# A graph layer's projection on one core: each engine's order shifted by a step, and opening statistics in two halves

**Profiler page.** One profiled execution on the slowest core, in us unless ns is written; L12 is line 12 of the kernel. 1 busy time (PEld: TensorE's weight loads), 2 busy tenths in 40 slices (PEclk: granted clock), 3 DMA queues, 4 the chain that ended last, 5 costly groups with the idle time before them and its releaser, 6 DMA issues. The chain is left out here.

```text
span 899.2 us, 14512 instructions
## 1 busy us (share of the span) xinstructions
PE 755.3 (84%) x5083; PEld 343.8 (38%) x5083; DVE 562.8 (63%) x909; ACT 466.5 (52%) x939; POOL 545.3 (61%) x379
## 2 busy tenths in 40 slices
PE   3566764899999999999999999999865854999996
PEld 1445552122222222222222222222213754988885
DVE  4955621877777777677777777777314572555563
ACT  2454441266767666666667666666740113444432
POOL 3655554187888878787878878787863302233332
PEclk9699987599999999999999999999986657999998
DMA  9767224111121212111111212120105426666660
GB/s 339 279 191 229 67 84 139 36 54 55 34 78 32 80 32 62 50 50 43 53 59 34 79 32 68 43 61 29 46 10 149 134 48 231 215 245 248 251 233 26
DMA packets 64695, 95.07 MB, mean 106 GB/s; under 512 B 11884, under 2 KB 51760, under 8 KB 62448
## 3 DMA queue, kind: packets, MB, share of 16 engines
q1 hardware_dynamic: 61680, 86.00, 28.8%
q0 software_dynamic: 2944, 8.14, 3.2%
HBM read 55.24 MB, written 15.61 MB: 79 GB/s over the span
## 5 line engine op out<-in xcount | busy, mean ns | idle before, releaser
L705 ACT ACTIVATE p_ring<-ps_e 128x512 f32<-128x512 f32 x512 | 285.3, 600 | 188.5 <-PE ps_e L659 186.3
L722 DVE TENSOR_REDUCE max_part<-ps_m 128x1 f32<-128x1024 f32 x256 | 308.9, 1219 | 115.9 <-PE ps_m L598 114.9
L575 POOL TENSOR_TENSOR pair_sum<-p_ring 128x1024 f32<-128x1024 f32 x128 | 298.7, 2353 | 113.5 <-PE ps_d L629 94.3
L659 PE MATMUL ps_e<-q_st,k_st 98*128 98x512 f16 x512 | 197.8, 388 | 22.1 <-ACT p_ring L705 15.1
L598 PE MATMUL ps_m<-k_st,q_st 96*128 96x512 f16 x512 | 200.1, 398 | 13.0 <-DMA q_st<-qh_scratch 10.6
L659 PEld LDWEIGHTS ps_e<-q_st,k_st 98*128 98x128 f16 x512 | 49.0, 97 | 251.6 <-ACT p_ring L705 165.5
L616 PE MATMUL ps_o<-p_ring,v_all 128*32 128x512 f32 x1024 | 136.4, 605 | 1.0 <-ACT p_ring L705 1.0
L1250 ACT ACTIVATE hid<-ps_h,b_b 128x128 f32<-128x128 f32 x184 | 52.7, 370 | 72.0 <-DVE b_b L1268 49.9
L1163 POOL DMA_INDIRECT out<-out_b,to_row x23 | 25.4, 1104 | 95.0 <-DVE out_b L1292 93.4
L629 PE MATMUL ps_d<-pair_sum,ones_b 128*32 128x512 f32 x512 | 67.5, 599 | 2.3 <-POOL pair_sum L575 2.3
L598 PEld LDWEIGHTS ps_m<-k_st,q_st 96*128 96x128 f16 x512 | 50.0, 100 | 43.0 <-DVE max_part L722 13.7
(11 more groups left out here) (190 smaller groups left out, 1014.0 us busy)
## 6 DMA issues: line engine op xcount, KB each, us to landing
adj_b<-in_adj SPq DMA_DIRECT2D x16, 1024.0 KB, 6.1
stage<-in_W SPq DMA_DIRECT2D x32, 512.0 KB, 3.8
w1h_b<-w1h SPq DMA_DIRECT2D x23, 512.0 KB, 3.5
w1l_b<-w1l SPq DMA_DIRECT2D x23, 512.0 KB, 4.5
k_st<-kh_scratch SPq DMA_DIRECT2D x24, 128.0 KB, 2.6
q_st<-qh_scratch SPq DMA_DIRECT2D x96, 32.0 KB, 2.4
x_all<-in_x SPq DMA_DIRECT2D x4, 512.0 KB, 5.4
kh_scratch<-qk SPq DMA_DIRECT2D x32, 64.0 KB, 2.1
```

The costliest lines, as they stand in the source:

```text
L575: nc.gpsimd.tensor_tensor(pair_sum[:, g % 2, :, :], tiles[:, 0:2, :], tiles[:, 2:4, :], ALU.add).then_inc(pairs_added, 1)
L659: nc.tensor.matmul(ps_e[j % 2][:, :], k_st[0:QM, head % 2, j * P:(j + 1) * P], q_st[0:QM, c, :], start=True, stop=True).then_inc(scores_do ...
L705: nc.scalar.activation(p_ring[:, n % RING, j % KG, :], ps_e[j % 2][:, :], ACT.Exp, scale=SCALE / MS).then_inc(probs_ready, 1)
L722: nc.vector.tensor_reduce(max_part[:, i:i + 1], ps_m[i % 2][:, :, :].rearrange("p a k -> p (a k)"), AX.X, ALU.max).then_inc(pair_max, 1)
```

**Starting point.**

| | before |
|---|---|
| time, median of 3 runs | 903.13 us (901.34 to 904.37) |
| the profiled execution's own time | 900.99 us |
| its span | 899.2 us |
| PE busy | 755.3 us (84%) |
| DVE busy | 562.8 us (63%) |
| POOL busy | 545.3 us (61%) |
| ACT busy | 466.5 us (52%) |
| granted TensorE clock, mean | 0.925 |

**Computes.**

```python
# x: (2048, 256) f32, adj: (2048, 2048) int32 of 0 and 1; _layernorm without gain or bias
def _L0_gnn_ref(node_feats, adj_matrix, w_self, w_neigh):
    s = adj_f @ node_feats[:, 0]
    has_neigh = jnp.sum(adj_matrix, axis=1) > 0
    s = jnp.where(has_neigh, s, jnp.zeros_like(s))
    neigh_term = s[:, None] * jnp.sum(w_neigh, axis=1)[None, :]
    return jax.nn.relu(node_feats @ w_self.T + neigh_term)

x = x + _L0_gnn_ref(_layernorm(x), adj, w_self, w_neigh)
# then y = _layernorm(x): q, k, v = y @ Wq + bq, y @ Wk + bk, y @ Wv + bv (8 heads of 32),
# softmax attention over 2048 tokens, @ Wo + bo, a layer norm with gain and bias,
# and of 8 experts (256 -> 1024 -> 256, gelu) the one with the highest gate; x = x + that
```

**Change tried.** In every engine's program of the projection the step of some operations changes. PE multiplies tile t in step t, behind the turn of tile t + 1, where it multiplied tile t + 1. Of a pair's four chunks of keys and queries the first comes a step earlier than the other three, and chunks stand ahead of the pair's second turn or values; values come a step later than the second turn. ACT's keeps follow the same order. POOL's second normalisation stands ahead of the splits. At the opening the statistics, the power and the scaling of the first column are done for tiles 0 to 7 and 8 to 15 separately. The diff without SyncE's loop and the head of POOL's split, which take their chunks from kept_at in the same way:

```diff
-        def chunks_at(t, lag):
-
-            p, c = divmod(t - lag, 2)
-            return [(p, 2 * c), (p, 2 * c + 1)] if 0 <= p < PAIRS else []
+        def made_at(t):
+
+            p, odd = divmod(t - 4, 2)
+            chunks = (0,) if odd == 0 else (1, 2, 3)
+            return [(p, c) for c in chunks] if 0 <= p < PAIRS else []
+
+        def kept_at(t):
+
+            p, odd = divmod(t - 5, 2)
+            return [NCH * p + 2 * odd, NCH * p + 2 * odd + 1] if 0 <= p < PAIRS else []
...
-            pool.wait_ge(x_var, 1)
-            nc.gpsimd.tensor_tensor(rstd[:, :], rstd[:, :], T["minus_half"][:, :], ALU.pow).then_inc(x_rstd, 1)
-            pool.wait_ge(x_scaled, 1)
+            for h in range(2):
+                part = slice(h * NH, (h + 1) * NH)
+                pool.wait_ge(x_var, h + 1)
+                nc.gpsimd.tensor_tensor(rstd[:, part], rstd[:, part], T["minus_half"][:, part],
+                                        ALU.pow).then_inc(x_rstd, 1)
+            pool.wait_ge(x_scaled, 2)
             normalise(0)
             normalise(1)
             for t in range(NT + 5):
                 if t + 2 < NT:
                     normalise(t + 2)
-                for p, c in chunks_at(t, 5):
-                    split(p, c)
-                if t % 2 == 0 and 2 <= t <= NT:
-                    second_norm(t // 2 - 1)
+                p, odd = divmod(t - 3, 2)
+                if odd == 0 and 0 <= p < PAIRS:
+                    second_norm(p)
+                for n in kept_at(t):
+                    split(n)
...
+            for h in range(2):
+                part = slice(h * NH, (h + 1) * NH)
+                for t in range(h * NH, (h + 1) * NH):
+                    if t % GT == 0:
+                        dve.wait_ge(x_in[t // GT], 16)
+                    nc.vector.bn_stats(stats[:, t, :], x_all[:, t, :]).then_inc(chain, 1)
+                    link.n += 1
+                dve.wait_ge(chain, link.base + link.n)
+                link(nc.vector.tensor_tensor(mean[:, part], stats[:, part, 1], stats[:, part, 4], ALU.add))
+                link(nc.vector.tensor_scalar(mean[:, part], mean[:, part], 0.5, None, ALU.mult))
+                link(nc.vector.tensor_tensor(half[:, part], stats[:, part, 1], mean[:, part], ALU.subtract))
+                link(nc.vector.tensor_tensor(half[:, part], half[:, part], half[:, part], ALU.mult))
+                link(nc.vector.tensor_tensor(rstd[:, part], stats[:, part, 2], stats[:, part, 5], ALU.add))
+                link(nc.vector.scalar_tensor_tensor(rstd[:, part], rstd[:, part], 1.0 / D, half[:, part], ALU.mult, ALU.add))
+                nc.vector.tensor_scalar(rstd[:, part], rstd[:, part], EPS, None, ALU.add).then_inc(x_var, 1)
+                if h == 0:
+                    dve.wait_ge(w_in["wn"], 16)
+                    link(nc.vector.tensor_reduce(wn_col[:, :], wn[:, :, :], AX.X, ALU.add))
+                    dve.wait_ge(consts, 3)
+                    nc.vector.tensor_tensor(wn_diag[:, :, :], ident[:, :].unsqueeze(1).to_broadcast([P, KC, P]),
+                                            wn_col[:, :].unsqueeze(2).to_broadcast([P, KC, P]),
+                                            ALU.mult).then_inc(wn_diag_s, 1)
+            for h in range(2):
+                part = slice(h * NH, (h + 1) * NH)
+                dve.wait_ge(x_rstd, h + 1)
+                link(nc.vector.tensor_tensor(col0[:, part], x_all[:, part, 0], mean[:, part], ALU.subtract))
+                link(nc.vector.tensor_tensor(col0[:, part], col0[:, part], rstd[:, part], ALU.mult))
+                for g in range(h * NG // 2, (h + 1) * NG // 2):
+                    tiles_g = slice(g * GT, (g + 1) * GT)
+                    nc.vector.tensor_tensor(diag[:, tiles_g, :], ident[:, :].unsqueeze(1).to_broadcast([P, GT, P]),
+                                            col0[:, tiles_g].unsqueeze(2).to_broadcast([P, GT, P]),
+                                            ALU.mult).then_inc(xn0_diag, 1)
+                nc.vector.scalar_tensor_tensor(nmr[:, part], mean[:, part], -1.0, rstd[:, part], ALU.mult,
+                                               ALU.mult).then_inc(x_scaled, 1)
...
+                pe.wait_ge(xn2t_kept, p + 1)
...
             turn(0)
-            own(0)
             for t in range(NT + 4):
                 if t + 1 < NT:
                     turn(t + 1)
-                if t % 2 and 3 <= t <= NT + 1:
-                    second((t - 3) // 2)
-                if t + 1 < NT:
-                    own(t + 1)
-                if t % 2 and 3 <= t <= NT + 1:
-                    values((t - 3) // 2)
-                for p, c in chunks_at(t, 4):
+                if t < NT:
+                    own(t)
+                for p, c in made_at(t):
                     queries_keys(p, c)
+                p, odd = divmod(t - 3, 2)
+                if odd == 0 and 0 <= p < PAIRS:
+                    second(p)
+                if odd and 0 <= p < PAIRS:
+                    values(p)
...
+            act.wait_ge(spread_out, N_SPREAD + 2)
             keep_xn(0)
-            act.wait_ge(spread_out, N_SPREAD + 2)
             for t in range(NT + 4):
                 if t < NT:
                     count(t)
                 if t + 1 < NT:
                     keep_xn(t + 1)
-                if t % 2 and 3 <= t <= NT + 1:
-                    keep_xn2((t - 3) // 2)
-                    keep_values((t - 3) // 2)
-                for p, c in chunks_at(t, 4):
+                for p, c in made_at(t):
                     keep_qk(p, c)
+                p, odd = divmod(t - 3, 2)
+                if odd == 0 and 0 <= p < PAIRS:
+                    keep_xn2(p)
+                if odd and 0 <= p < PAIRS:
+                    keep_values(p)
```

More of the change, by code:

```diff
@@ L81, in phase_project @@
     KEPT = 4
+    NH = NT // 2
     with ExitStack() as ctx:
@@ L166, in _ @@
                     load_adj(t + RING)
-                for p, c in chunks_at(t, 5):
-                    n = NCH * p + c
+                for n in kept_at(t):
+                    p, c = divmod(n, NCH)
                     w, half_d = CHUNKS[c]
@@ L200, in second_norm, with split @@
                                             ALU.add, ALU.mult).then_inc(xn2_ready, 1)
-            def split(p, c):
-                n = NCH * p + c
+            def split(n):
                 pool.wait_ge(qk32_ready, n + 1)
```

**Effect.** New time over old: 0.9669, so faster.

The changed kernel takes 875.53 us, the median of 4 runs (872.20 to 876.14), against 903.75 us (901.34 to 907.38) of the kernel before beside it. The ratio is 0.9669, with a 95% interval of 0.9627 to 0.9712: 28.2 us faster, 13 us more than the 15 us that were forecast (9 and 7, less 0.7). The profiled executions differ by 24.9 us (900.99 and 876.14), as that of the kernel before is one of its shorter ones.

A forecast was written before the change was run, and what follows sets the result against it. It took the alternation of ACT and PE to set the pace, with no engine full, and POOL together with DVE as next limit. 903.1 - 9 (steady part) - 7 (tail) + 0.7 (opening) = 888 us, between 880 and 896.

The forecast's parts named there:

- 9 and 7, less 0.7: Forecast gains of about 9 us in the projection's steady part and 7 us in its tail, less 0.7 us in the opening.
- the alternation of ACT and PE: Steady projection: PE's product waits 2.51 us for ACT's keep, ACT's next count waits behind that product; this sets the pace.
- the price of the steady part: Projection's steady part: about 13 us for a pair, 1.6 us less, over five or six pairs, about 9 us.
- POOL and the row sums are the next limit: Steady projection after the change: POOL together with DVE limits, at 12.3 us for a pair, expected as about 13.
- the hold: POOL held by DVE's row sum: POOL's 8.81 us less about 1.3 of holding, plus two sums of 2.39 us.
- a sixth pair of the forecast: Steady part was counted as five or six pairs, each 1.6 us shorter.
- The tail: Last tile's variance to the next phase's first load: POOL gets splits earlier, 24.2 us becomes 17, about 7 less.
- The opening: Projection's start: costs a little, about 0.7 us later.
- the first diagonal: Opening: it stands behind both halves' statistics and seven more small DVE operations, about 0.7 us later.
- power of 2.94 us: Opening: the single power of 2.94 us comes in two halves after the change.
- The strongest way to the other side: POOL's second normalisation ahead of splits and denser sums make an equally long loop, opening loses 2 to 3: 906 us; slower 0.03.

**Why the prediction was right in its direction and wrong in its size.**

The main cause of the 28.2 us is that two operations no longer stand, in an engine's fixed order, where they wait for another engine and hold finished work behind them. The first is PE's product of a tile, which stood right behind the turn whose result ACT had still to keep. With the product alone a step later the kernel took 888.55 us against 903.18, 14.6 us less. In the one profile of each, the sixth to the sixteenth row sum drew together by 8.3 us (68.73 to 60.40), and some 3 us came from a higher granted clock at the projection's end. The second is the second turn of a pair, which waits for POOL's second normalisation and held two ready chunks of keys and queries. With those chunks moved ahead of it and of the values as well, the kernel took 879.89 us, 8.7 us less again (the kernel before stood at 903.18 and 903.47 us beside the two), and PE's wait for the second normalisation fell from 13.0 to 5.9 us. The changed kernel is at 875.53 us. The last 4.4 us were not tried apart: they may lie in the chunks' split into one and three, POOL's order or the opening, and part of them in the clock, as one group of eight products behind the last row sum took 3.78 us in the profile of the 879.89 us kernel and takes 1.89 in the changed one. The values' own step is worth nothing that shows: with the values put back beside the second turn the time was 875.89 us.

Point by point:

- That the alternation of ACT and PE set the pace was right. PE had waited 21.0 us for ACT's kept tile between 42 and 105 us; that wait is gone. With the product put back into its old place in the changed kernel it was 26.1 us between 42 and 106 us, and the time 888.32 us.
- The step that failed is the price of the steady part. The forecast took 1.6 us off a pair and 9 us in all, since it put POOL's work and two whole row sums in series, 12.3 us, and rounded that up to 13. Measured, five pairs went from 13.75 to 11.08 us each, 2.7 us off a pair and 13.3 us in all, with POOL busy 53.28 of 55.42 us, or 10.7 us a pair.
- That POOL and the row sums are the next limit was right, and the 12.3 us were too high in the hold. A row sum does hold POOL: a cast beside one took 2.51 us where it takes 0.40, a subtraction 2.60 where it takes 0.67. Each of the ten sums between 42.15 and 97.57 us lengthened one operation of POOL by 1.9 to 2.1 us, not by the 2.39 us that were charged. With 2.0 us the forecast's own sum, 7.5 us of POOL's work and two holds, gives 11.5 us, against 11.08 measured, and the rounding up to 13 was a margin without a reason. The Trainium skill, in the section "SBUF: two separate sides" of the page SBUF — State Buffer, describes the port pair that VectorE and GpSimd share as an exclusive lock: a VectorE operation with two inputs in SBUF and a GpSimd operation that reads SBUF keep each other out, and the one that starts first has the pair for its whole length. The trace agrees: the cast that began at 60.28, just after a sum at 60.26, ended at 62.79, 0.25 us after the sum.
- The stretch from the last row sum to the last variance had no term of its own; a sixth pair of the forecast would give it 1.6 us at most. It went from 12.80 us to 8.38: before, the last count on ACT ran from 119.82 us, 8.6 us behind the start of its row sum at 111.19, and now it starts 4.0 us behind it (101.58 and 97.57).
- The tail, from the last variance to the next phase, came out in size, and about half of that is luck: 24.21 us became 17.17, against 17 forecast. That POOL gets its splits earlier holds: it was idle for 12.3 us of the tail before (24.21 less 11.96) and is for 5.3 us now (17.17 less 11.90). But the last two groups of eight products for the values took 3.66 and 3.50 us at a low granted clock before, and 1.89 us each now: 3.4 us that the forecast did not have. With the product alone moved these took 1.98 and 1.99 us and the tail was 20.45 us, so the new order itself gave about 3.3 us (20.45 to 17.17), where 7 were forecast.
- The opening cost nothing that shows: 0.7 us later was forecast, and the first row sum started 0.3 us earlier. In three other kernels with the changed opening it started between 22.77 and 23.63 us, and in three with the old one between 22.46 and 22.99, so this is no more than scatter. The step that was off is the first diagonal, which was to come 0.7 us later and started at 15.68 us in place of 15.71. The first power, 1.67 us, was over at 11.04, while DVE waited for w_neigh and summed it, and so no power of 2.94 us stood ahead of the diagonal any more. That paid for the small operations that were added.
- The strongest way to the other side, a new loop through POOL's second normalisation ahead of the splits, did not come so. The second normalisation stood ahead of the same splits in the kernel before; in the sequence of all steps it only changed places with the normalisation of the next tile. A wait for it does appear now and then, without the splits, and POOL's new order does not make it: with the product alone moved and POOL's order as before, PE waited 13.0 us for it between 42 and 106 us, and 8.6 in the changed kernel. In the longest gap between two row sums of the changed kernel, 9.44 us, the second normalisation is held by a sum, PE's second turn waits for it, ACT's keep for that, and the count and the next finish for ACT:

```profile
82.19 2.29 DVE L285 CUSTOM_DVE_ANT_0 junk_v<-adj_b,xn 128x2048 f32<-128x2048 int32 x1
...
82.36 3.08 POOL L206 TENSOR_SCALAR xn_all<-x_all,minus_mean,rs 128x256 f32<-128x256 f32 x2
...
85.50 1.11 PE L356 MATMUL ps_y<-ident,xn_all 128*128 128x128 f32 x4 [4.84 <-POOL xn_all L206]
...
86.65 0.60 ACT L428 ACTIVATE xn_t<-ps_y 128x512 f32<-128x512 f32 x1 [5.21 <-PE ps_y L356]
...
87.14 1.90 ACT L413 ACTIVATE junk_a<-adj_b 128x2048 f32<-128x2048 int32 x1
...
89.23 0.39 DVE L293 SCALAR_TENSOR_TENSOR sg_col<-r_col,s_col 128x1 f32<-128x1 f32 x1 [4.75 <-ACT junk_a L413]
```

What sets the pace of the changed kernel's steady part is mostly POOL. With each chunk's cast on POOL done twice, POOL was busy 4.5 us longer between the 6th and the 16th row sum and the sums moved by 5.3 us; from the 6th sum to the next phase some 15.7 us of work made 12.9 us of time. What makes the rest, such as the gap of 9.44 us, stays open.

**What to carry to other kernels.**

Where engines run a fixed order and none is full, look in each order for the operation that waits for another engine's result of the same step, and put behind it only what must follow; what is ready goes ahead. Moving the waiting operation by one step here gave 14.6 us, and moving finished work ahead of another gave 8.7. Moving the values, for which ACT waits, gave nothing (875.89 and 875.53 us), though that wait stood in the table of waits with 15.5 us against 6.1. For the new limit count the engine that fills up next with the contention as one sees it in the rows (here about 2.0 us for a sum), without a margin on top. Before a stretch that came out as forecast is put down to the order, compare its granted clock.

**What the runs showed of the hardware.**

The granted TensorE clock changes between its two levels inside the tail, and that is part of the tail's time. In the kernel before, PE idled 2.50 us ahead of the last values but one at 122.35, then 2.12 us ahead of the last second turn at 131.59 and 0.69 us ahead of the last values at 132.93. In both groups of values the granted clock was near 0.50, the level of 1.2 GHz (0.52 from 122.35 to 125.90). First the two in the timeline, then busy times and clock of two stretches:

```profile
122.35 3.66 PE L350 MATMUL ps_v<-wv,xn_t 128*128 128x256 f32 x8 [2.50 <-ACT xn_t L411]
...
131.59 0.65 PE L340 MATMUL ps_y<-ident,xn_all 128*128 128x128 f32 x4 [2.12 <-POOL xn_all L199]
132.93 3.50 PE L350 MATMUL ps_v<-wv,xn_t 128*128 128x256 f32 x8 [0.69 <-ACT xn_t L411]
```

```profile
128.40:132.90 4.50, 1.72 (x9) 1.03 (x8) 0.00 (x0) 1.54 (x3) 4.23 (x9) 0.97 0.20 58
132.93:134.90 1.97, 1.97 (x5) 1.61 (x6) 0.00 (x0) 0.00 (x0) 0.71 (x2) 0.50 0.34 100
```

In the changed kernel PE goes from the last chunks to the second turn without a wait, and the same eight products run at 1.00, the level of 2.4 GHz:

```profile
111.40:113.90 2.50, 1.81 (x11) 1.39 (x10) 0.00 (x0) 1.04 (x3) 2.30 (x5) 1.00 0.35 105
113.88:115.80 1.92, 1.92 (x10) 1.71 (x9) 0.00 (x0) 0.47 (x1) 1.47 (x3) 1.00 0.98 305
```

They take 1.89 us instead of 3.50 us, and the group before it, at 107.28, takes 1.89 us instead of 3.66: together 3.4 us of the tail's 7.0 us.

The pause just ahead does not decide it. With the product alone a step later PE idled the same 2.12 and 0.69 us ahead of the same operations, and the clock was 1.00 from 120.49 to 122.30:

```profile
119.14 0.66 PE L340 MATMUL ps_y<-ident,xn_all 128*128 128x128 f32 x4 [2.12 <-POOL xn_all L199]
...
120.49 1.99 PE L350 MATMUL ps_v<-wv,xn_t 128*128 128x256 f32 x8 [0.69 <-ACT xn_t L410]
```

With each chunk's cast on POOL done twice in the kernel before, the last values but one took 1.99 us behind the same wait of 2.50 us. And with the product put back in the changed kernel PE waited up to 2.6 us ten times between the 6th and the 16th row sum, was busy 39.37 of 63.09 us, and the granted clock of the whole stretch was 1.00. What makes the clock fall, and whether a kernel's other executions have it at the same places, these runs do not show: each kernel has one profile.
